# The combine product in full fp32, with expert outputs written once, in a fused vision layer

## The edit

The combine weights are copied once, in fp32, from the PSUM bank by ScalarE; the expert outputs are written once, in fp32, by VectorE; the combine product is one fp32 matmul in place of three fp32r ones. The two subtractions on VectorE and one rounding on ScalarE go, and the semaphores between them. `eo` lies where `slot_hi` lies.

```diff
-        ccls_hi = keep("ccls_hi", [P, E, 2], f32r)
-        ccls_lo = keep("ccls_lo", [P, E, 2], f32r)
+        ccls = keep("ccls", [P, E, 2])
-        slot_hi = keep("slot_hi", [P, E, 2 * W], f32r)
+        slot_hi, = phase(("slot_hi", [P, E, 2 * W], f32r))
+        eo = keep("eo", [P, E, 2 * W])
...
 # tensor: comb_out
                 for e in range(E):
                     if b == 0 and c == 0 and e == E - 1:
-                        pe.wait_ge(eo_split, (g + 1) * E)
+                        pe.wait_ge(eo_summed, (g + 1) * E + 1)
                     o = b * D + c * P
-                    m = mm3(outT_bank(c, attn)[:, 0:NT], slot_hi[:, e, o:o + P], slot_lo[:, e, o:o + P],
-                            cT_hi[k][:, e, :], cT_lo[k][:, e, :], e == 0, e == E - 1)
+                    m = nc.tensor.matmul(outT_bank(c, attn)[:, 0:NT], eo[:, e, o:o + P], cT[k][:, e, :],
+                                         start=e == 0, stop=e == E - 1)
...
 # scalar
-            def expert_hi(g, e):
-                act.wait_ge(eo_summed, g * E + e + 2)
-                copy(slot_hi[:, e, :], eo_f[:, :]).then_inc(eo_rounded, 1)
...
-                copy(cT_hi[j][:, 2 * k:2 * k + 2, 0:NQ],
-                     cT_bank(b, k, attn).rearrange("p (e n) -> p e n", e=2)).then_inc(cT_rounded, 1)
+                copy(cT[j][:, 2 * k:2 * k + 2, 0:NQ],
+                     cT_bank(b, k, attn).rearrange("p (e n) -> p e n", e=2)).then_inc(cT_copied, 1)
...
 # vector
-                nc.vector.tensor_tensor(eo_f[:, :].rearrange("p (b d) -> p b d", b=G), o,
+                nc.vector.tensor_tensor(eo[:, e, :].rearrange("p (b d) -> p b d", b=G), o,
                                         b2_b[:, :].rearrange("p (a d) -> p a d", a=1).to_broadcast([P, G, D]),
                                         ALU.add).then_inc(eo_summed, 1)
 
-            def expert_lo(g, e):
-                dve.wait_ge(eo_rounded, g * E + e + 1)
-                lo(slot_lo[:, e, :], eo_f[:, :], slot_hi[:, e, :]).then_inc(eo_split, 1)
-
-
-            def comb_cT(g, b, k, attn):
-                n, j = g * G + b, 0 if attn else b % 2
-                dve.wait_ge(cT_rounded, n * E // 2 + k + 1)
-                lo(cT_lo[j][:, 2 * k:2 * k + 2, 0:NQ], cT_bank(b, k, attn).rearrange("p (e n) -> p e n", e=2),
-                   cT_hi[j][:, 2 * k:2 * k + 2, 0:NQ]).then_inc(cT_split, 1)
```

More of the change, by code:

```diff
@@ L174, in vit_tower @@
             ("d", [P, 2, R, M // 2], f32), ("yd", [P, 2, R, D], f32))
-        w1_lo, w1_hi, hT_hi, hT_lo, w2_hi, w2_lo, eo_f, xrow, gray = phase(
+        w1_lo, w1_hi, hT_hi, hT_lo, w2_hi, w2_lo, _, xrow, gray = phase(
             ("w1_lo", [P, J // 2, C, 2 * P], f32r), ("w1_hi", [P, J // 2, C, 2 * P], f32r),
             ("hT_hi", [P, RING, W], f32r), ("hT_lo", [P, RING, W], f32r),
-            ("w2_hi", [P, 2, 2, D], f32r), ("w2_lo", [P, 2, 2, D], f32r), ("eo_f", [P, 2 * W], f32),
+            ("w2_hi", [P, 2, 2, D], f32r), ("w2_lo", [P, 2, 2, D], f32r), ("eo_gap", [P, 2 * W], f32),
             ("xrow", [P, CH, R * D], f32), ("gray", [P, R + 2, XW], f32))
[L183 to L188, removed]
+        _, cT0, _, _ = phase(
+            ("next_x", [P, 2, R * D + 2 * C * NT], f32), ("cT0", [P, E, NT], f32),
+            ("next_g", [P, 6112], f32), ("lo_gap0", [P, E, NT], f32))
+        cT1, _, _ = phase(
+            ("cT1", [P, E, NT], f32), ("hi_gap", [P, 3088], f32), ("lo_gap1", [P, E, NT], f32))
+        cT = (cT0, cT1)
         ps = ctx.enter_context(nc.psum_tensor("ps", [P, 8 * 512], f32))
@@ L325, in vit_tower @@
         eo_summed = sem("eo_summed")
-        eo_rounded = sem("eo_rounded")
-        eo_split = sem("eo_split")
         crinv_ready = sem("crinv_ready")
@@ L330, in vit_tower @@
         cT_ready = sem("cT_ready")
-        cT_rounded = sem("cT_rounded")
-        cT_split = sem("cT_split")
+        cT_copied = sem("cT_copied")
         outT_ready = sem("outT_ready")
@@ L649, in attn_xT @@
                 if comb and b < 2:
-                    pe.wait_ge(cT_split, prev * G * E // 2 + b + 1)
+                    pe.wait_ge(cT_copied, prev * G * E // 2 + b + 1)
                 if comb and b >= 2:
@@ L837, in comb_cT @@
                 if attn and b == 1 and k >= 2 or attn and b >= 2:
-                    pe.wait_ge(cT_split, n + E // 2 + k - 1)
+                    pe.wait_ge(cT_copied, n + E // 2 + k - 1)
                 if not attn and b >= 1:
-                    pe.wait_ge(cT_split, n + k + 1)
+                    pe.wait_ge(cT_copied, n + k + 1)
                 for e in (2 * k, 2 * k + 1):
@@ L849, in comb_out @@
                 if c == 0:
-                    pe.wait_ge(cT_split, (n + 1) * E // 2)
+                    pe.wait_ge(cT_copied, (n + 1) * E // 2)
                 if c == 0 and b == 0:
                     pe.wait_ge(ccls_copied, g + 1)
-                    pe.wait_ge(eo_split, (g + 1) * E - 1)
+                    pe.wait_ge(eo_summed, (g + 1) * E)
                 if c == 0 and b == 1 and not attn:
@@ L1281, in class_weights @@
                 act.wait_ge(act_setup, 14)
-                copy(ccls_hi[:, :, 0], cexpT[:, :]).then_inc(act_setup, 1)
+                copy(ccls[:, :, 0], cexpT[:, :]).then_inc(act_setup, 1)
             def attention_first():
@@ L1328, in comb_attention @@
                 attn_front(g, 0, True)
-                expert_hi(prev, E - 1)
                 attn_front(g, 1, True)
@@ L1448, in experts @@
                                 comb_cT(g, 0, k, not last)
-                        if last or not (final and odd):
-                            expert_hi(g, e)
                 tile(0, 1, False)
@@ L1562, in _ @@
             nc.vector.memset(xcls_lo[:, :, :].bitcast(f32), 0.0)
-            nc.vector.memset(ccls_hi[:, :, :].bitcast(f32), 0.0)
-            nc.vector.memset(ccls_lo[:, :, :].bitcast(f32), 0.0).then_inc(halo_zero, 1)
+            nc.vector.memset(ccls[:, :, :], 0.0).then_inc(halo_zero, 1)
             dve.wait_ge(taps_loaded, 16)
@@ L1663, in class_weights @@
                 dve.wait_ge(act_setup, 15)
-                lo(ccls_lo[:, :, 0], cexpT[:, :], ccls_hi[:, :, 0]).then_inc(dve_setup, 1)
-                dve.wait_ge(dve_setup, 9)
             SETUP_LINKS = link.n + 14
@@ L1850, in expert_sum @@
                 o = bank(4, 2).rearrange("p (b d) -> p b d", b=G)
-                nc.vector.tensor_tensor(eo_f[:, :].rearrange("p (b d) -> p b d", b=G), o,
+                nc.vector.tensor_tensor(eo[:, e, :].rearrange("p (b d) -> p b d", b=G), o,
                                         b2_b[:, :].rearrange("p (a d) -> p a d", a=1).to_broadcast([P, G, D]),
                                         ALU.add).then_inc(eo_summed, 1)
-            def expert_lo(g, e):
-                dve.wait_ge(eo_rounded, g * E + e + 1)
-                lo(slot_lo[:, e, :], eo_f[:, :], slot_hi[:, e, :]).then_inc(eo_split, 1)
-            def comb_cT(g, b, k, attn):
-                n, j = g * G + b, 0 if attn else b % 2
-                dve.wait_ge(cT_rounded, n * E // 2 + k + 1)
-                lo(cT_lo[j][:, 2 * k:2 * k + 2, 0:NQ], cT_bank(b, k, attn).rearrange("p (e n) -> p e n", e=2),
-                   cT_hi[j][:, 2 * k:2 * k + 2, 0:NQ]).then_inc(cT_split, 1)
             def comb_cls(k):
-                nc.vector.tensor_copy(cT_hi[k][:, :, NQ:NT], ccls_hi[:, :, :])
-                nc.vector.tensor_copy(cT_lo[k][:, :, NQ:NT], ccls_lo[:, :, :]).then_inc(ccls_copied, 1)
+                nc.vector.tensor_copy(cT[k][:, :, NQ:NT], ccls[:, :, :]).then_inc(ccls_copied, 1)
             def comb_rinv(g):
@@ L1977, in comb_attention @@
                 attn_front(g, 0, True)
-                expert_lo(prev, E - 1)
                 attn_front(g, 1, True)
@@ L1987, in comb_attention @@
                 attn_mask(g, 0, link)
-                comb_cT(prev, 1, 0, True)
-                comb_cT(prev, 1, 1, True)
                 attn_v(g, 0)
-                comb_cT(prev, 1, 2, True)
-                comb_cT(prev, 1, 3, True)
                 attn_g(g, 1)
@@ L2006, in comb_attention @@
                 comb_fin(prev, 1, True)
-                comb_cT(prev, 2, 0, True)
-                comb_cT(prev, 2, 1, True)
                 attn_front(g, 3, True)
                 attn_mask(g, 2, link)
-                comb_cT(prev, 2, 2, True)
-                comb_cT(prev, 2, 3, True)
                 attn_res(g, 1, link, prev)
@@ L2023, in comb_attention @@
                 attn_v(g, 3)
-                comb_cT(prev, 3, 0, True)
-                comb_cT(prev, 3, 1, True)
                 comb_fin(prev, 2, True)
@@ L2030, in comb_attention @@
                 attn_pT(g, 3, True)
-                comb_cT(prev, 3, 2, True)
-                comb_cT(prev, 3, 3, True)
                 attn_stats(g, 2, link)
@@ L2112, in experts @@
                                 edge_sum(t, pair, acc_bank, link)
-                        if final and odd:
-                            for k in range(E // 2 - 1):
```

(7 more changed lines are left out.)

## The program it belongs to

```python
logits = jnp.einsum('bnd,esd->bnes', xn, sn)
dispatch = jax.nn.softmax(logits, axis=1)
combine = jax.nn.softmax(logits.reshape(b, n, e * s), axis=-1)
slots = jnp.einsum('bnd,bnes->besd', xn, dispatch)
h = jnp.einsum('besd,edh->besh', slots, w1) + b1[None, :, None, :]
h = jax.nn.gelu(h, approximate=False)
eo = jnp.einsum('besh,ehd->besd', h, w2) + b2[None, :, None, :]
eo = eo.reshape(b, e * s, DIM)
out = jnp.einsum('bmd,bnm->bnd', eo, combine)
```

## Baseline

| what | before |
|---|---|
| median time (range of 3 runs) | 1392.17 us (1391.08 to 1392.65) |
| profiled execution: its time, its span | 1393.92 us, 1392.1 us |
| TensorE busy | 1319.1 us, 95% |
| VectorE busy | 943.8 us, 68% |
| ScalarE busy | 824.9 us, 59% |
| GpSimd busy | 399.2 us, 29% |
| share of TensorE on the chain that ended last | 73% |

### Its profile

The page is one execution under the profiler, slowest core; times in us unless marked ns, Lnnn a source line. Parts: engine busy times, 40 slices in busy tenths (PEclk is TensorE's granted clock), DMA queues, the critical chain, the costliest instruction groups (busy, mean ns, idle before and its releaser), DMA issues.

```text
span 1392.1 us, 24467 instructions
## 1 busy us (share of the span) xinstructions
PE 1319.1 (95%) x8149; PEld 1137.9 (82%) x8149; DVE 943.8 (68%) x1847; ACT 824.9 (59%) x1653; POOL 399.2 (29%) x318
## 2 busy tenths in 40 slices
PE   6987999999989999999989999999998999999998
PEld 5876678888889668888979777888888867888898
DVE  6467767767866867677867676777686677343443
ACT  3246785656545786565645687556555588555552
POOL 2002134444201124444301213354410212444420
PEclk9989999999999999999999999999999999999999
DMA  5000024333100004434200003343400002333310
GB/s 167 1 1 1 1 95 140 105 124 120 50 16 9 8 31 145 132 116 129 83 8 16 9 9 125 113 139 98 133 19 16 17 0 63 105 98 99 96 39 31
DMA packets 89753, 94.29 MB, mean 68 GB/s; under 512 B 6680, under 2 KB 81488, under 8 KB 89680
## 3 DMA queue, kind: packets, MB, share of 16 engines
q1 hardware_dynamic: 89680, 93.38, 21.3%
HBM read 86.03 MB, written 4.21 MB: 65 GB/s over the span
## 4 chain that ended last, share of the span: by engine, by line
PE 73%; DVE 15%; ACT 5%; issue 4%; DMA 1%; SPq 1%; POOL 0%; DVEq 0%; ACTq 0%; POOLq 0%
PE ps L548 21%; PE ps L550 20%; PE ps L549 20%; PE ps L783 5%; PE ps L553 5%; DVE ps L1528 2%; DVE cT_lo L1477 2%; PE ps L572 1%; PE ps L575 1%; DVE dT L1820 1%; ACT dT L1205 1%; DVE fin L1882 1%; DMA xrow<-in_x_dram 1%; DVE hres L1736 1%; DVE eo_f L1851 1%
## 5 line engine op out<-in xcount | busy, mean ns | idle before, releaser
L548 PE MATMUL ps<-w_hi,hT_lo 128*128 128x256 f32 x1024 | 293.8, 287 | 8.1 <-DVE hT_lo L1477 4.1
L550 PE MATMUL ps<-w_hi,hT_hi 128*128 128x256 f32 x1024 | 289.6, 283 | 0.0
L549 PE MATMUL ps<-w_lo,hT_hi 128*128 128x256 f32 x1024 | 289.2, 282 | 0.0
L1234 ACT ACTIVATE ps<-ps,b1T 128x512 f32<-128x512 f32 x256 | 168.0, 656 | 115.8 <-PE ps L550 115.7
L501 POOL TENSOR_TENSOR w_lo<-w_in,w_hi 128x512 fp32r<-128x512 f32 x128 | 165.0, 1291 | 247.8 <-ACT w_hi L1052 247.8
L506 POOL TENSOR_TENSOR w_lo<-w_in,w_hi 128x512 fp32r<-128x512 f32 x128 | 165.7, 1294 | 240.3 <-DVE w_hi L1844 240.3
L1477 DVE TENSOR_TENSOR hT_lo<-ps,hT_hi 128x512 fp32r<-128x512 f32 x256 | 173.9, 687 | 79.4 <-ACT hT_hi L1052 70.4
L548 PEld LDWEIGHTS ps<-w_hi,hT_lo 128*128 128x128 f32 x1024 | 195.1, 191 | 33.3 <-DVE eo_f L1851 11.7
L548 PE MATMUL ps<-slot_hi,w_lo 128*128 (+3 forms) x536 | 209.8, 391 | 0.0
L550 PE MATMUL ps<-slot_hi,w_hi 128*128 (+3 forms) x536 | 207.1, 386 | 0.0
L549 PE MATMUL ps<-slot_lo,w_hi 128*128 (+3 forms) x536 | 206.1, 385 | 0.0
(11 more groups left out here) (273 smaller groups left out, 2633.9 us busy)
## 6 DMA issues: line engine op xcount, KB each, us to landing
w_in<-in_L_ffn_w_dram SPq DMA_DIRECT2D x256, 256.0 KB, 2.7
xrow<-in_x_dram SPq DMA_DIRECT2D x14, 768.0 KB, 5.3
b_b<-in_L_ffn_b_dram SPq DMA_DIRECT2D x32, 128.0 KB, 3.1
out_dram<-fin SPq DMA_DIRECT2D x16, 256.0 KB, 2.0
gray<-gray SPq DMA_DIRECT2D x24, 112.0 KB, 2.3
x_p<-in_x_dram SPq DMA_DIRECT2D x2, 768.0 KB, 5.2
sn_n<-n_L_ffn_slot_embeds_dram SPq DMA_DIRECT2D x1, 1024.0 KB, 9.6
gray<-gray SPq DMA_DIRECT2D x24, 15.0 KB, 2.1
```

The costliest lines, as they stand in the source:

```text
L548: nc.tensor.matmul(o, w_lo, x_hi, start=first, stop=False, skip_group_check=shared)
L549: nc.tensor.matmul(o, w_hi, x_lo, start=False, stop=False, skip_group_check=shared)
L550: return nc.tensor.matmul(o, w_hi, x_hi, start=False, stop=last, skip_group_check=shared)
L1234: nc.scalar.activation(bank(k), bank(k), ACT.Gelu, bias=b1T[:, bass.ds(e * J + j, 1)])\
```

## Expected

The prediction took TensorE to bound the merged combine and attention. Its terms, 19.7 - 7.5 - 2.5 - 2.5 - 1.5 = +5.7 us, gave 1398 us, 8 times in 10 between 1391 and 1404.5 us.

## On the chip

Run time went up by 0.71%.

| what | before | after |
|---|---|---|
| median time | 1391.62 us (4 runs) | 1400.97 us (4 runs, 1400.44 to 1402.30) |
| ratio, 95% interval | | 1.0071, 1.0053 to 1.0088 |
| profiled execution: its time, its span | 1393.92 us, 1392.1 us | 1400.79 us, 1398.9 us |
| TensorE busy | 1319.1 us | 1333.2 us |
| VectorE busy | 943.8 us | 864.9 us |

The change costs 9.4 us. (With a fourth run, the median of before is 1391.62 us and not the 1392.17 us of three.) Both the engine that bounds the kernel and the two that don't moved as the diff says: TensorE has 14.1 us more busy time, VectorE 78.9 us less, ScalarE 21.9 us less. (The profiled execution of before was 2.3 us above its median, so the two spans differ by only 6.8 us.)

A forecast was written before the change was run, and what follows sets the result against it.

The forecast's parts named there:

- TensorE bounds the stage, and the product adds 19.7 us: Merged combine and attention: TensorE busy 64.4 of 71 us; a product rises from 0.36 to 0.437 us, +19.7 us over 256.
- The waits for the combine weights' low half give back 7.5 us: On TensorE: waits of 5.3 and 2.6 us for these low halves go almost wholly, giving back 7.5 us.
- The wait for VectorE's final sum (combine output plus residual) gives back 2.5 us: On TensorE: the 8.8 us wait, behind two removed subtractions but also g and the probabilities, shrinks by 2.5 us.
- Behind that wait the clock comes back for 2.5 us: TensorE after the final sum's wait: clock 0.52 for 3.4 us costs some 1.6 us a group; about half returns, 2.5 us.
- Shorter queues elsewhere give 1.5 us: VectorE's queues elsewhere, expert stages included, become shorter and may give back another 1.5 us.
- The way in which the time would have come out not slower: Merged stages: longer products cover all 8.8 us of final sum waits, the low clock (4.8 us) never comes; time 1391 us.

## Review

### Why the prediction came out as it did

The kernel became slower by 9.4 us, from 1391.6 to 1401.0 us; 1398 us was forecast, with a range from 1391 to 1404.5 us. The main cause is the product: one fp32 matmul of 258 columns takes TensorE 0.436 us, three reduced (fp32r) passes take 0.36 us, and all 256 products lie on TensorE's own path. Shown both ways: the fp32 product put alone into the kernel before, on the high halves alone, costs 20.0 us (1412.4 us), and three reduced passes put back into the changed kernel, over the rounded values alone, give 19.0 us (1381.9 us). Leaving out the subtractions and the rounding gives back 10.4 to 11.4 us, which isn't enough.

- **TensorE bounds the stage, and the product adds 19.7 us.** Right, within 1 us: 20.0 and 19.0 us were measured. The price was read from the convolution, another fp32 product in the trace before, by the distance between starts and not by the duration of a record.
- **The waits for the combine weights' low half give back 7.5 us.** Right for the larger part and wrong for the smaller. Both waits are gone, 5.3 us ahead of the first products of a merged stage (the combine woven into the next group's attention) and 2.6 us ahead of transposes. But in each merged stage the 0.75 us gained ahead of the transposes turned into 0.37 us of new wait for the probabilities and 0.33 us more for the final sum, so of the 2.6 us next to nothing was given back. What made up for it is a clock that the step left out (below). With that one subtraction put back, the kernel takes 1410.5 us, 9.6 us more, so it carries most of what the change gives back.
- **The wait for VectorE's final sum (combine output plus residual) gives back 2.5 us.** This step failed. The wait grew from 8.8 to 9.8 us. The removed subtractions did run ahead of it on VectorE, but almost wholly in the time in which VectorE had to wait for ScalarE's rounding of g, an operand of the attention: they held up the next subtraction by 0.27 us. After the change VectorE sits idle for 3.17 us until ScalarE, through with a table load, two exponentials and two copies, has rounded g. With the final sum of the changed kernel moved ahead of that wait on VectorE, and nothing else changed, the kernel takes 1387.2 us, 13.8 us less.
- **Behind that wait the clock comes back for 2.5 us.** This failed with it: the granted clock was 0.67 in the mean of the 5.2 us after the wait, and the eight products there took 1.76 us longer than undisturbed ones, against 1.61 us before. It came back in another place, which the prediction didn't name: the first products of a merged stage had run at 0.62 behind a wait for the combine weights, 1.5 us too long in two stages, and run at 1.00 now.
- **Shorter queues elsewhere give 1.5 us.** The direction was right and the size too small: the wait for the hidden layer's low half fell from 4.1 to 0.2 us, and small waits for the attention's residual and in dispatch by 1.8 us more, while the wait for the expert sum grew by 1.0 us, and 0.6 us passed ahead of the first combine products.

The credits summed to 14.0 us, and 10.4 to 11.4 us were measured. The two profiles show where they lie: 7.9 us (combine weights) + 3.9 us (hidden layer) + 1.8 us (residual and dispatch) + 3.1 us (clock of the first products) - 1.0 us (final sum) - 0.5 us (clock behind it) - 1.0 us (probabilities, in the merged stages) - 1.0 us (expert sum) - 0.6 us (ahead of the first products) = 12.6 us. Their spans differ by 6.8 us where the product alone adds 19.5 us, which is 12.7 us given back; that is more than the medians say, as the profiled execution of before was 2.3 us above its median. So the forecast total was near by some luck: two credits of 2.5 us each did not come, and two that were too small or not named, the hidden layer's wait and the first products' clock, stood in for them. Since the low clock comes in some stages and not in others, this sum is an account of two profiles and not a proof. The way in which the time would have come out not slower, the longer products covering the wait for the final sum, failed too: with the fp32 product put alone into the kernel before, the wait stayed at 8.8 us. The longer products of the first image stand ahead of the products that ScalarE's chain starts from as well as ahead of the wait, and so move both.

### What to carry to other kernels

Where TensorE is busy for nine tenths of a stage, work taken from other engines is worth only the waits that it ends, and each microsecond added to TensorE counts in full: here 79 us less on VectorE and 22 us less on ScalarE were worth 10 to 11 us, and 20 us more on TensorE cost 19 to 20. A wait that goes can come back at the next thing that is not ready, as the 0.75 us ahead of the transposes did. Before a wait is credited to an instruction that is removed, follow the waiting engine one step further back: if the engine named in the row is itself idle until another one delivers, the removed work was in a gap. A wait held by the order of a queue is cured by moving one instruction, and here that was worth more than the change cost.

### What the runs showed of the hardware

- A full fp32 product of 258 columns is recorded as two matmuls and costs 0.436 us, 3.6 times a reduced pass of 0.12 us: next to three reduced passes (0.36 us) it is 21% dearer.
- TensorE's granted clock fell behind short waits: 0.52 over 3.4 us after a wait of 2.9 us, 0.67 over 5.2 us after one of 3.3 us, and, in two stages of three, 0.62 over 4.4 us after one of 1.8 us; in the remaining stage the same wait left it at 1.00. In the mean these lie between its levels of 1.2 and 2.4 GHz. With the wait cut to 0.3 us the clock stayed at 1.00 and the same eight products took 3.59 us instead of 5.25, so a third of the gain (1.66 of 4.61 us) came from the clock and not from the wait.
- ScalarE's load of its function table took 1.28 us ahead of the exponentials in each merged stage, and stood in ScalarE's order ahead of the rounding that held the wait; no run here takes it away. The Trainium skill, ScalarE: Activation LUTs, section What ACT_TABLE_LOAD costs, gives about 1283 ns for the load, and the trace agrees. The section adds a drain, about 2.66 us in all for a switch; here the first exponential starts 1.29 us after the load does (389.54 to 390.83), and the instruction before the load ends at 389.52, so the trace shows no such drain on either side.
